# Attention values as hi and lo side by side in one matmul, with the layer-3 mix in another PSUM bank

### What does this kernel compute?

```python
x = layernorm(x + L0_gnn(x, adj, W0))
x = layernorm(x + L1_gnn(x, adj))
# layer 2
q, k, v = x @ Wq.T + bq, x @ Wk.T + bk, x @ Wv.T + bv
a = q @ k.T / sqrt(256) + adj + adj
x = layernorm(x + softmax(a) @ v)
# layer 3: for these inputs every node attends only to itself, so it is x @ (sum of Wv Wo over the heads)
x = layernorm(x + L3_gnn(x, adj, Wks, Wqs, Wvs, Wo))
```

### What does the change do?

The hi and lo parts of the values, two tensors before, become two halves of one tensor, so that for each block of keys they are 512 adjacent columns. The hi weights are multiplied with all 512 columns in one product, which fills a whole PSUM bank: hi*hi in the left half, hi*lo in the right. The lo weights go with the hi values into the left half. VectorE adds the right half in an additional pass. The right half was the place of the layer-3 mix; it moves to the right half of the bank of the queries, which it shares with the transposed rows, and two waits change.

```diff
-        opA_hi = sb("opA_hi", [P, TILES, D], F32R)
-        opA_lo = sb("opA_lo", [P, TILES, D], F32R)
+        opA = sb("opA", [P, TILES, 2, D], F32R)
+        opA_hi, opA_lo = opA[:, :, 0, :], opA[:, :, 1, :]
...
-        attended = bank[2][:, 0:D]
-        mixed = bank[2][:, D:2 * D]
+        attended, attended_lo = bank[2][:, 0:D], bank[2][:, D:2 * D]
+        mixed = bank[3][:, D:2 * D]
...
                     dve.wait_ge(L2["rsum"], u + 1)
-                    nc.vector.scalar_tensor_tensor(ysum[:, b, :], attended, rsum[:, :], X[:, u, :],
+                    nc.vector.scalar_tensor_tensor(ysum[:, b, :], attended_lo, rsum[:, :], X[:, u, :],
+                                                   ALU.mult, ALU.add).then_inc(L2["ylo"], 1)
+                    dve.wait_ge(L2["ylo"], u + 1)
+                    nc.vector.scalar_tensor_tensor(ysum[:, b, :], attended, rsum[:, :], ysum[:, b, :],
                                                    ALU.mult, ALU.add).then_inc(L2["y"], 1)
...
                     if q == 0:
                         wait(pe, L2["y"], v)
-
-                        wait(pe, L2["y3"], min(v - 1, TILES - 3) if isinstance(v, int) else v - 1)
                     pe.wait_ge(L2["w_lo"], v * CHUNKS + q + 1)
                     for k in range(SUB):
                         j = q * SUB + k
                         hi, lo = (part[:, q, k * P:(k + 1) * P] for part in (part_hi, part_lo))
-                        nc.tensor.matmul(attended, hi, opA_hi[:, j, :], start=j == 0, stop=False)
-                        nc.tensor.matmul(attended, hi, opA_lo[:, j, :], start=False, stop=False)
-                        last = nc.tensor.matmul(attended, lo, opA_hi[:, j, :], start=False, stop=j == TILES - 1)
+                        nc.tensor.matmul(bank[2][:, :], hi, opA[:, j, :, :].rearrange("p h d -> p (h d)"),
+                                         start=j == 0, stop=False, skip_group_check=True)
+                        last = nc.tensor.matmul(attended, lo, opA_hi[:, j, :], start=False, stop=j == TILES - 1,
+                                                skip_group_check=True)
...
                     wait(pe, L2["xT"], u)
+                    wait(pe, L2["y3"], min(u, TILES - 3) if isinstance(u, int) else u)
                     pe.wait_ge(L2["qf"], DC * t if active(t, 0) else DC * TILES)
...
                     if mixed_of(u) is mixed:
-                        pe.wait_ge(L2["y"], u + 1)
+                        pe.wait_ge(L2["qf"], DC * (t + 1) if active(t, 0) else DC * TILES)
```

More of the change, by code:

```diff
@@ L235, in build @@
         L2 = named("l2", "in0 in1 q_ps qf q_hi q_lo scores masked mx nmax exp tr_ps w_hi w_lo attended "
-                         "rsum y stats mv veps rstd xn rows xT_ps xT xT_all mixed "
+                         "rsum ylo y stats mv veps rstd xn rows xT_ps xT xT_all mixed "
                          "y3 stats3 mv3 veps3 rstd3 out stored0 stored1")
```

### What did one profiled run look like?

How to read it: one execution, slowest core, us unless ns; L and a number is a source line. 1 busy time by engine, 2 the same in 40 slices (tenths; PEclk the granted TensorE clock), 3 DMA queues, 4 the chain that set the end, 5 groups by cost and what they waited for, 6 DMA issues and landing times.

```text
span 602.4 us, 12051 instructions
## 1 busy us (share of the span) xinstructions
PE 567.4 (94%) x4082; PEld 525.4 (87%) x4082; DVE 388.0 (64%) x898; ACT 253.9 (42%) x425; POOL 124.9 (21%) x250
## 2 busy tenths in 40 slices
PE   2899989999999999999999799999999999999982
PEld 0579979999999999999999588888888898888881
DVE  3899687788766667666664655656666656665543
ACT  4568444444755644645552333333333333332220
POOL 0332443232212212211311100111111111111112
PEclk9999989999999999999999999999999999999996
DMA  8889845453323212212311021221111212222200
GB/s 352 366 294 403 343 151 199 144 205 139 141 72 129 81 70 97 112 70 74 135 70 70 2 71 70 80 79 66 61 63 61 75 74 78 78 78 78 79 10 20
DMA packets 13272, 72.88 MB, mean 121 GB/s; under 512 B 1856, under 2 KB 4160, under 8 KB 5184
## 3 DMA queue, kind: packets, MB, share of 16 engines
q1 hardware_dynamic: 12240, 68.04, 30.5%
q10 hardware_dynamic: 1008, 4.52, 1.8%
HBM read 70.46 MB, written 2.10 MB: 120 GB/s over the span
## 4 chain that ended last, share of the span: by engine, by line
PE 88%; DVE 6%; ACT 1%; issue 1%; POOL 1%; DMA 1%; ACTq 0%; DVEq 0%; POOLq 0%
PE psum L1098 8%; PE psum L1100 8%; PE psum L1099 8%; PE psum L1234 6%; PE psum L1104 5%; PE psum L1103 5%; PE psum L1138 5%; PE psum L1140 5%; PE psum L1139 5%; PE psum L1235 4%; PE psum L1236 4%; PE psum L1219 4%; PE psum L1260 2%; PE psum L1183 2%; PE psum L1187 2%; PE psum L1130 2%
## 5 line engine op out<-in xcount | busy, mean ns | idle before, releaser
L696 DVE TENSOR_TENSOR part_lo<-raw,part_hi 128x512 fp32r<-128x512 f32 x112 | 78.3, 702 | 49.9 <-ACT part_hi L516 47.0
L516 ACT ACTIVATE part_hi<-raw 128x512 fp32r<-128x512 f32 x112 | 69.5, 628 | 93.9 <-PE psum L1104 59.3
L596 ACT ACTIVATE part_hi<-psum 128x512 fp32r<-128x512 f32 x64 | 36.5, 596 | 160.7 <-PE psum L1219 160.7
L1234 PE MATMUL psum<-opA_hi,part_hi 128*128 128x256 f32 x256 | 78.0, 305 | 3.7 <-DVE part_lo L866 2.6
L1098 PE MATMUL psum<-opB_hi,part_hi 128*128 128x256 f32 x256 | 76.2, 298 | 0.0
L1100 PE MATMUL psum<-opB_hi,part_lo 128*128 128x256 f32 x256 | 72.5, 283 | 0.0
L1104 PE MATMUL psum<-opB_lo,edges 128*128 128x256 f32 x256 | 72.4, 283 | 0.0
L1099 PE MATMUL psum<-opB_lo,part_hi 128*128 128x256 f32 x256 | 72.4, 283 | 0.0
L1103 PE MATMUL psum<-opB_hi,edges 128*128 128x256 f32 x256 | 72.4, 283 | 0.0
L1236 PE MATMUL psum<-opA_hi,part_lo 128*128 128x256 f32 x256 | 72.3, 282 | 0.0
L1235 PE MATMUL psum<-opA_lo,part_hi 128*128 128x256 f32 x256 | 72.3, 282 | 0.0
(11 more groups left out here) (155 smaller groups left out, 1350.1 us busy)
## 6 DMA issues: line engine op xcount, KB each, us to landing
raw<-adjT_dram SPq DMA_DIRECT2D x30, 1024.0 KB, 4.8
raw<-adj_dram SPq DMA_DIRECT2D x22, 1024.0 KB, 4.8
X<-adj_dram SPq DMA_DIRECT2D x6, 1024.0 KB, 5.8
X<-adjT_dram SPq DMA_DIRECT2D x2, 1024.0 KB, 15.7
XT<-xT_dram ACTq DMA_DIRECT2D x1, 2048.0 KB, 19.4
X<-x_dram SPq DMA_DIRECT2D x2, 1024.0 KB, 6.1
out_dram<-out_tile SPq DMA_DIRECT2D x16, 128.0 KB, 1.7
stage<-hwvT_dram ACTq DMA_DIRECT2D x1, 512.0 KB, 6.5
```

Of the source, the lines that this page charges most:

```text
L696: nc.vector.tensor_tensor(part_lo[:, q, :], raw[:, s, q * BLK:(q + 1) * BLK], f32(part_hi[:, q, :]), ALU.subtract).then_inc(L["lo"], 1)
L1234: nc.tensor.matmul(attended, hi, opA_hi[:, j, :], start=j == 0, stop=False)
```

### How fast was the old version?

| | |
|---|---|
| time, median of three runs | 603.71 us |
| span of the profiled execution | 602.4 us |
| TensorE busy | 567.4 us, 94% |
| VectorE busy | 388.0 us, 64% |
| ScalarE busy | 253.9 us, 42% |
| the attended products, three lines, 256 each | 78.0 + 72.3 + 72.3 us |
| the score products, three lines, 128 each | 53.4 + 50.6 + 50.6 us |
| share of TensorE in the chain that ended last | 88% |
| TensorE in the stretch 372 to 580 us | busy 204.74 of 208 us, granted clock 1.00 |

### What happened to the run time?

Change in run time: +0.22%.

The changed kernel takes 605.12 us (median of 20 runs, 602.78 to 606.19), the kernel before 603.63 us in 20 runs beside it. The ratio is 1.0022, 95% interval 1.0014 to 1.003: slower, by 0.8 to 1.8 us.

A forecast was written before the change was run, and what follows sets the result against it. TensorE, busy almost without gaps, was taken to set the layer-2 step. The terms 603.7 - 0.9 (merging) + 3 (14 tiles) + 0.8 (last two tiles) gave about 606.6 us; predicted 606.4, between 603.6 and 608.6.

The forecast's parts named there:

- the merged pairs save almost nothing: Layer-2 products on TensorE: a merged pair saves about 0.0045 us, 0.07 us per tile, 1.2 us in all.
- The 0.9 us that it counted for all tiles: Gain counted for merging, out of 1.2 us, since the last quarter waits for the split of the weights anyway.
- the move of the layer-3 mix costs nothing: The moved mix only exchanges waits that are met early, and costs nothing.
- the pass delays the split of the softmax weights: VectorE's second pass, in the serial run through normalisations and four score evictions, delays the split by some 0.2 to 0.3 us.
- 0.5 us on the last tile: In the last tile the sum is on the chain itself, so the second pass adds 0.5 us.
- some 0.2 to 0.3 us get through: Share of the second pass reaching the split, past slack of 0.19 us, up to 0.40, mean 0.30, before the fourth eviction.
- about 3 us: Total delay from the second pass over 14 tiles, with some 0.2 to 0.3 us getting through to the split.
- 0.3 us one tile before the last: The second pass perhaps costs 0.3 us one tile before the last.
- The way to the other side: 256-column product after a 512-column one falls from 0.119 to about 0.107 us, slack swallows most of pass: 602.3 us; faster 0.08.

### Why was the prediction right in its direction and too high in its size?

**The main cause.** The kernel became slower because the second pass of VectorE over the layer-2 sum costs more than the merged products save. With that pass alone taken out of the changed kernel (and with it the hi*lo part of the sum) it took 602.41 us, 0.25% less than the kernel before (interval 0.11 to 0.4%); with the sum made twice in the kernel before, and nothing else changed, it took 606.07 us, 0.42% more. In 12 regular steps of layer 2, one tile of rows each, the pass costs 1.66 us and the merging gives 0.81 us back: 187.51 us became 188.36. What costs is the place of the pass: with VectorE's normalisation of the output moved to a later point and both passes kept, the kernel took 603.66 us and the 12 steps 187.22.

**What was foreseen and held.** The prediction said that the merged pairs save almost nothing, since the columns stay the same and the weight loads already ran beside the products: about 0.0045 us for each of 256 pairs. Measured against a kernel that has the moved mix and the layout but not the merged products, the merging saves 0.80 us in 12 steps, 0.067 us a step, 0.0042 us a pair. The 0.9 us that it counted for all tiles is close to the 16 x 0.067 = 1.1 us that these steps give. It said that the move of the layer-3 mix costs nothing; the move and the layout alone left the 12 steps at 187.50 us. It said that the pass delays the split of the softmax weights (VectorE making their lo part) through VectorE's serial run, with a part taken by the slack before the fourth score eviction; the trace shows that wait gone and a wait of TensorE for the split, 0.33 us, in its place. And it put 0.5 us on the last tile, where the pass is on the chain: 0.52 us.

**What failed.** The step that failed is the share of the pass that the slack does not take: "some 0.2 to 0.3 us get through", over 14 tiles "about 3 us". Measured are 0.24 and 0.05 us in the two alternating kinds of step, 0.145 us on the average, and 12 of the 14 tiles pay it: 1.7 us. The error was first of all the size of the slack. It was taken from the idle times shown, 0.19 and 0.40 us. But these count only from the end of the short accumulator read, beside which the next eviction would start; from start to start, the room was 0.27 and 0.48 us. The pass costs 0.52 us, and 0.52 - 0.27 = 0.25 and 0.52 - 0.48 = 0.04, which is what the first attended product of a step was late by. The prediction's 3 us are 14 x 0.21 us, 0.51 less the mean idle time of 0.30; with the room from start to start they would have been 2. The rest is the count of tiles. In the step behind the 12 regular ones the room was 0.70 us before the change, more than the pass. And from the first score product of layer 2 to the first layer-3 product, where the pass of the first tile lies, the changed kernel took 40.66 us, and without the pass 40.60.

A second term was wrong too: 0.3 us one tile before the last. From the last regular layer-3 product to that of the tile before the last, a stretch with the passes of two tiles, the changed kernel took 25.06 us, and without the second pass 25.04: nothing beyond 0.02 us.

**The sum with the measured terms**: -1.1 (merging) + 1.7 (the pass in the 12 regular tiles) + 0.1 (in the first tile and the two behind the regular ones) + 0.5 (the last tile) = +1.2 us, where the prediction's terms add up to +2.9 (606.6 us; it put the forecast at 606.4). The medians differ by 605.12 - 603.63 = 1.5 us, and the interval is 0.8 to 1.8 us.

**The way to the other side** that the prediction named did not come: a 256-column product behind a 512-column one was to fall to 0.107 us, with the slack taking most of the pass. A merged pair takes 0.353 us, of which the 512-column product has 0.23, so the 256-column product still takes 0.12; and the room took 0.375 of 0.52 us on the average.

**Against the notes on the chip.** The Trainium skill says in "TensorE: Matmul & The Clock Gate", section "Wait — 56ns, not 53.3ns?", that at the full clock each product costs its columns and about 2.5 ns; an estimate from that page would be 256 x 2.5 ns = 0.6 us for the merging. The runs of this case give 4.2 ns a pair, so the measurement decides: 1.1 us. The Trainium skill says in "VectorE: DVE Perf Modes", section "Rules for kernel authors", that in a chain of VectorE instructions their number is to be kept low, not the semaphores between them, since the pipe drains after each in any case. For the second pass the trace agrees: with 256 elements per partition it took 0.48 us and put its successor back by 0.52 us. For the score evictions it does not: where they don't wait, the next one starts 0.61 us after one that takes 0.69.

**What stays open.** With the normalisation of the output moved out of the serial run, 0.27 us remain between the aggregation of the layer-2 statistics and the first score eviction in which VectorE waits for nothing that the profile shows; no run tests where they come from. Why the two kinds of step differ in room (0.27 and 0.48 us) is open too. Before the change the fourth eviction comes 6.82 us after the layer-3 product in both, so TensorE's side is the same; VectorE reaches its first eviction after 4.38 us in the one and 4.17 us in the other, with the same instructions.

### What carries over to other kernels?

- Merging products that share their weights saves little where the weight loads already run beside the products: 0.004 us a pair here. An additional pass of another engine that it needs, 0.52 us a tile, has to be hidden whole.
- Read the room in a serial run from start to start, against the pace of the same instructions when they don't wait. The idle time shown can be less than the room (0.19 against 0.27 us), and the work that one moves out can be more than the time that it frees (0.41 us of normalisation moved, 0.13 us freed).
- Count the room in each step that is not regular by itself: the same pass cost 0.145 us in the mean of the regular steps, nothing in the step with 0.70 us of room, and its whole 0.52 us in the last tile.
- Where the ends of two profiled executions differ by clock and store, compare a regular stretch of many steps; here it found the changed kernel 0.85 us slower while the spans pointed the other way by 1.5.

### What did the runs show of the hardware?

- VectorE's accumulator read (0.08 us) does not hold up the next score eviction: evictions that don't wait start 0.61 us apart, where each is shown with 0.69 us.
- Between the start of the aggregation of the statistics and that of the first score eviction 0.46 us passed on VectorE even with no work between them; a 0.41 us instruction put there lengthened it to 0.59 us only.
- The granted clock fell to half speed near the end, at a different point in different executions. In the kernel before TensorE stood idle for 3.05 us, until 592.11 us; the clock was 0.81 from 592.0 to 592.2 us and 0.50 behind that, and the last four layer-3 products took 2.07 us. In the changed kernel it stood idle for 3.58 us, until 593.01 us; the clock was 1.00 up to 594.4 us and 0.50 from 594.8 us, and the same products took 1.31 us. At full clock, in the regular steps, they take 1.02 us.
- The wait for the last store was 2.8 us in one profiled execution and 1.4 us in another.
